# A graph network layer whose output is finished chunk by chunk inside the edge loop

## The chip, the cores and the metric

The kernel runs on one core of a Trainium2 chip. The metric is the device time of one execution in microseconds; for the kernel before it is the median of three runs.

## What is computed

There are N = 3125 nodes with 96 features and E = 103125 edges (src, dst), sorted by dst, each with 17 attributes. Cut to what matters:

```
h   = relu(layernorm(x))
w   = relu(edge_attr @ W1.T + b1) @ W2.T + b2          # per edge, 17 -> 96 -> 96
msg = w * h[src]                                       # per edge
agg = segment_sum(msg, dst)                            # per node, 33 edges on average
out = x + relu(h @ Ws.T + bs + agg @ Wn.T + bn)        # per node
```

All of it is fp32. The edge part is the bulk of the work: 806 tiles of 128 edges.

## The kernel before

**Tiling.** Four tiles of 128 edges make a block, four blocks a half, two halves a unit. There are 202 blocks: unit 0 is written out, units 1 to 24 are a hardware loop (`Fori`) on every engine, and two blocks (REST) are left for the end. Each engine has its own program, and a turn (`turn(u, s)`) is its share of block s of unit u; the engines are coupled by semaphores alone.

**Start.** x is loaded (node p * 25 + c in partition p, column c), normalised on VectorE, ScalarE and GpSimd together, stored to `h_rows` in device memory by SyncE (L263, L264), and split into three bf16 parts `h_part`. `hT` gets the transposed h with two rows of ones beneath it (L385, L789). VectorE casts the destinations, finds the first destination of each block (`base_b`) and counts destinations outside of their block's window of 32 nodes into `misfits`, the flag. Where the flag is above zero a general path does every tile again; all engines read the flag (`flag_on`, L214) near their end. With the reference's inputs it is zero.

**Loop.** For each half GpSimd waits for the half's indices and for the products of the half before last, whose buffer it overwrites, and issues 14 indirect DMAs (L299, `gather`), each of which brings the 128 rows h[src] of one tile. The last two tiles of each half don't go that way: VectorE builds one-hot "picks" (L692) and TensorE multiplies them with `h_part` (L510), and VectorE sums the parts (L711). TensorE transposes the attributes (L470), makes layer 1 (L478) and layer 2 (L485); ScalarE evacuates (L374, L380) and splits attributes (L362, L367). VectorE multiplies layer 2's result with the gathered rows (L703, `message`), makes the one-hot of the destinations (L718), and TensorE sums the messages over a window (L496, `scatter`), which VectorE adds into `aggT` at the window's place (L731, `aggregate`). TensorE's turn s does layer 1 of block s, layer 2 of s-1 and the scatter of s-2; VectorE's turn s does the product of s-1 and the addition of s-2. SyncE loads attributes, picks' indices and the gathers' indices (L253) of each half; the last of these waits until the gathers that used the buffer have landed.

**End.** Output column groups q = 0 to 4 hold five columns c each, that is, strided nodes. `own(q)` multiplies h with Ws into five banks of PSUM (L461), spread over the last turns. When all additions are done (`agg_done`), L591 multiplies a strided view of aggT with Wn on top of it, VectorE takes the ReLU and adds x (L848), and SyncE stores each group (L282).

Of the kernel before, what the change touches and what calls it, by code (L numbers as in the profile page):

```python
# [28 lines left out]
NQ = NC // 5  # L29
# [41 lines left out]
def gnn_layer(nc, x, src, src_rows, dst, attr, attr_rows, w1, w1_part, b1, w2, ws, wn, out):  # L71
# [6 lines left out]
    out_v = out.rearrange("(p c) f -> p c f", p=NP)  # L78
# [3 lines left out]
    with ExitStack() as ctx:  # L82
# [27 lines left out]
        hT = sb("hT", [D + 2, NC, NP])  # L110
# [8 lines left out]
        outside = sb("outside", [P, 2])  # L119
        misfits = sb("misfits", [1, 1], i32)  # L120

# [37 lines left out]
        w_in, dst_in, h_out, stored = (sem(n) for n in ("w_in", "dst_in", "h_out", "stored"))  # L159
# [25 lines left out]
        out_ps, out_ready = sem("out_ps"), sem("out_ready")  # L185
# [39 lines left out]
        ps_out = [ps_g[0], ps_g[1], ps_l1[0], ps_l1[1], ps_l2[0]]  # L225
        assert len(ps_out) == NQ

# [7 lines left out]
        def _(sp):  # L235
# [44 lines left out]
            for q in range(NQ):  # L280
                sp.wait_ge(out_ready, q + 1)
                sp.dma_start(out_v[:, 5 * q:5 * q + 5], h_sb[:, 5 * q:5 * q + 5]).then_inc(stored, 16)  # L282
            sp.wait_ge(stored, 16 * NQ)


        @block.gpsimd
        def _(pool):
# [3 lines left out]
            pool.iota(iota_i[:, :], [[1, SWEEP]], base=0, channel_multiplier=0).then_inc(iota_set, 1)  # L291
            pool.memset(aggT[:, :], 0.0).then_inc(agg_zero, 1)
# [46 lines left out]
        def _(act):  # L339
# [41 lines left out]

            def node_evacuate(i):
                act.wait_ge(node_ps, i + 1)
                n = min(4, NC - 4 * i)
                a.copy(hT[0:D, 4 * i:4 * i + n, :],  # L385
                       ps_g[i % 2][0:D, 0:n * NP].rearrange("p (c n) -> p c n", c=n)).then_inc(node_sb, 1)

            def turn(u, s, last=False):
# [13 lines left out]
                if early and 2 * s + 1 < NODE_TASKS:  # L402
                    node_evacuate(2 * s + 1)

# [3 lines left out]
            for s in range(UNIT):  # L408
# [7 lines left out]
                turn(0, s)  # L416
            with act.Fori(1, UNITS) as u:
                for s in range(UNIT):
                    turn(u, s)
            for s in range(REST):  # L420
                turn(UNITS, s, last=True)
            with act.If(flag_on(act) > 0):
# [15 lines left out]
        def _(pe):  # L438
# [18 lines left out]
            def own(q):  # L457


                for c in range(5):  # L460
                    mm(ps_out[q][0:NP, c * D:(c + 1) * D], hT[:, 5 * q + c, :], ws_sb[:, :],  # L461
                       start=(c == 0), stop=False)
# [88 lines left out]
            pe.wait_ge(own_rows, 1)  # L551
            for s in range(REST):
                turn(UNITS, s, last=True)
                if s == 0:
                    pe.wait_ge(evac_done, peg_before(UNITS, 0))
                    own(0)
                    own(1)
            layer2(UNITS, REST - 1)
            pe.wait_ge(relu_done, BLOCKS)
            own(2)  # L560
            scatter(UNITS, REST - 2)
            scatter(UNITS, REST - 1)
            own(3)
            pe.wait_ge(msg_done, BLOCKS - 1)
            own(4)
            with pe.If(flag_on(pe) > 0):
# [19 lines left out]
                pe.wait_ge(m_agg, SWEEPS * TILES)  # L586

            pe.wait_ge(agg_done, BLOCKS)
            for q in range(NQ):
                for c in range(5):  # L590
                    last = mm(ps_out[q][0:NP, c * D:(c + 1) * D], aggT[:, 5 * q + c:N:NC], wn_sb[:, :],  # L591
                              start=False, stop=(c == 4))
                last.then_inc(out_ps, 1)
# [3 lines left out]
        def _(dve):  # L597
# [42 lines left out]
            dve.wait_ge(iota_set, 3)  # L640
# [4 lines left out]
            v.tensor_copy(iota_f[:, :], iota_i[:, :]).then_inc(pick_done, 1)  # L645

# [10 lines left out]

            dve.wait_ge(whi_done, 1)
# [37 lines left out]
            def message(u, s):  # L696
# [5 lines left out]
                wait_count(dve, scat_done, b - 1)  # L702
                v.tensor_tensor(msg[s % 2][:, :, :],  # L703
# [29 lines left out]
            def turn(u, s, last=False):  # L733
# [43 lines left out]
            for s in range(UNIT):  # L777
# [5 lines left out]
                if s == 5:  # L783
                    dve.wait_ge(count_ps, 1)

                    v.tensor_scalar(misfits[:, :], ps_count, float(-PADS), None,
                                    ALU.add).then_inc(flag_ready, 1)
                if s == 6:
                    v.memset(hT[D:D + 2, :, :], 1.0).then_inc(own_rows, 1)  # L789
# [18 lines left out]
            with dve.If(flag_on(dve) > 0):  # L808

                dve.wait_ge(agg_done, BLOCKS)  # L810
# [33 lines left out]

            for q in range(NQ):
                dve.wait_ge(out_ps, q + 1)
                cs = slice(5 * q, 5 * q + 5)
                v.scalar_tensor_tensor(h_sb[:, cs, :], ps_out[q][0:NP, 0:5 * D].rearrange("p (c f) -> p c f", c=5),  # L848
                                       0.0, x_sb[:, cs, :], ALU.max, ALU.add).then_inc(out_ready, 1)
# [42 lines left out]
```

## Time and profile before

| | |
|---|---|
| median of three runs | 939.36 us (939.12 to 941.29) |
| span of the profiled execution | 937.5 us (its own time is not given beside the span) |
| TensorE busy | 782.7 us, 83% |
| TensorE weight loads, in parallel | 682.9 us, 73% |
| VectorE busy | 485.5 us, 52% |
| ScalarE busy | 311.0 us, 33% |
| GpSimd busy | 685.2 us, 73% |
| mean granted TensorE clock | 0.941 of full speed |

Busy is the time with an instruction in execution; register, branch, semaphore and DMA-issuing instructions aren't counted. The span runs from the first to the last instruction. PE is TensorE, PEld its weight loads, DVE VectorE, ACT ScalarE, POOL GpSimd, SP SyncE; a q behind an engine's name is its instruction queue. An fp32 matmul shows as two instructions, each with its weight load.

### The profile page before, as it was taken

To read this page: it belongs to the slowest core of one execution; us is meant where nothing else is said; L and a number is where in the kernel's file an instruction comes from. 1 tells how busy PE (TensorE), PEld (TensorE's weight loads), DVE (VectorE), ACT (ScalarE), POOL (GpSimd) and SP (SyncE) were. 2 spreads that over 40 slices of the span, in tenths; PEclk is the share of its full clock that TensorE was granted. 3 is DMA by queue.
4 is the path that set the end of the run, shared out by engine and by line. 5 is a ranking of instruction groups with operands and counts; after the bars stand their busy time and mean duration, and the time that the engine had idled before them with its cause. 6 is when DMAs were issued, how large, how long until landed. Compare 5 with 4: busy or idle time off the path is not lost.

```text
span 937.5 us, 22321 instructions
## 1 busy us (share of the span) xinstructions
PE 782.7 (83%) x6823; PEld 682.9 (73%) x6823; DVE 485.5 (52%) x2186; ACT 311.0 (33%) x530; POOL 685.2 (73%) x723
## 2 busy tenths in 40 slices
PE   0698887898888987888997898888987888987897
PEld 0587776787777776777786787777776777876787
DVE  7564555455555555554455455555555554554541
ACT  3633333333333333333233333333333333333320
POOL 4877777777777777777777777777777777777770
PEclk9889999989999999999799989999999999899995
DMA  5132222222222222222222222222232222222211
GB/s 155 38 64 53 52 63 50 52 63 50 52 63 50 52 63 51 51 63 51 50 63 50 52 63 50 52 63 50 52 63 51 51 63 50 51 63 52 50 41 52
DMA packets 46257, 53.11 MB, mean 57 GB/s; under 512 B 20635, under 2 KB 34038, under 8 KB 46244
## 3 DMA queue, kind: packets, MB, share of 16 engines
q0 software_dynamic: 22656, 34.84, 18.8%
q1 hardware_dynamic: 23588, 18.11, 6.6%
q8 instruction: 6, 0.10, 0.0%
q14 instruction: 7, 0.06, 0.0%
HBM read 50.50 MB, written 2.40 MB: 56 GB/s over the span
## 4 chain that ended last, share of the span: by engine, by line
POOL 62%; issue 23%; DMA 11%; PE 2%; POOLq 0%; SPq 0%; DVE 0%; ACT 0%; DVEq 0%
POOL gathered L299 62%; DMA gathered<-h_rows,idx 6%; DMA idx<-src_half 4%; PE ps_l L591 1%; DMA x_sb<-x_in 1%; PE ps_g L591 0%; PE ps_l L461 0%; DMA h_rows<-h_sb 0%; POOL tmp_n L309 0%; POOL h_sb L313 0%; SPq L253 0%; POOLq L82 0%; DVE stats L616 0%; POOLq L198 0%; PE ps_ag L496 0%
## 5 line engine op out<-in xcount | busy, mean ns | idle before, releaser
L299 POOL DMA_INDIRECT gathered<-h_rows,idx x708 | 676.8, 956 | 220.2 <-issue 215.5
L510 PE MATMUL ps_g<-h_part,pick 125*128 125x288 bf16 x2450 | 359.1, 300 | 0.0
L703 DVE TENSOR_TENSOR msg<-ps_l,gathered 128x384 f32<-128x384 f32 x202 | 112.6, 558 | 407.2 <-issue 292.4
L510 PEld LDWEIGHTS ps_g<-h_part,pick 125*128 125x128 bf16 x2450 | 248.8, 107 | 64.3
L374 ACT COPY stackT<-ps_t 122x512 bf16<-122x512 bf16 x202 | 118.2, 585 | 457.7 <-PE ps_t L470 453.1
L485 PEld LDWEIGHTS ps_l<-w_sb,relu 97*128 97x128 f32 x1616 | 217.7, 196 | 5.5
L485 PE MATMUL ps_l<-w_sb,relu 97*128 97x96 f32 x1616 | 212.8, 275 | 0.0
L692 DVE TENSOR_SCALAR pick<-srcx 125x256 bf16<-125x256 f16 x1250 | 204.8, 241 | 5.1
L496 PE MATMUL ps_ag<-hot,msg 128*96 128x32 f32 x1616 | 168.7, 249 | 44.5 <-DVE aggT L731 44.4
L496 PEld LDWEIGHTS ps_ag<-hot,msg 128*96 128x96 f32 x1616 | 159.3, 170 | 53.2 <-issue 52.0
L470 PE MATMUL ps_t<-ident_b,stack 128*122 128x128 bf16 x808 | 84.2, 228 | 82.3 <-DVE stack L671 80.6
L470 PEld LDWEIGHTS ps_t<-ident_b,stack 128*122 128x122 bf16 x808 | 75.1, 140 | 103.1 <-issue 94.5
L380 ACT ACTIVATE relu<-ps_l 96x512 f32<-96x512 f32 x202 | 120.3, 596 | 3.1 <-PE ps_l L478 3.1
L367 ACT CAST stack<-nat_r 128x816 bf16<-128x816 f32 x51 | 44.9, 879 | 124.7 <-DVE nat_r L665 124.7
L478 PE MATMUL ps_l<-stackT,w_s 122*96 122x512 bf16 x202 | 79.5, 394 | 0.0
L718 DVE TENSOR_TENSOR hot<-local,iota_f 128x128 f32<-128x128 f32 x202 | 60.1, 297 | 7.6 <-DVE srcx L679 4.0
L711 DVE TENSOR_REDUCE gathered<-ps_g 128x96 f32<-128x288 f32 x98 | 44.0, 449 | 5.5 <-PE ps_g L510 3.7
L362 ACT CAST stack<-nat 128x816 bf16<-128x816 f32 x51 | 45.3, 888 | 0.0
L731 DVE TENSOR_TENSOR aggT<-aggT,ps_ag 96x32 f32 x202 | 37.4, 185 | 1.7 <-PE ps_ag L496 1.4
L478 PEld LDWEIGHTS ps_l<-stackT,w_s 122*96 122x96 bf16 x202 | 25.8, 128 | 0.0
L665 DVE TENSOR_TENSOR nat_r<-nat,stack 128x272 f32<-128x272 f32 x51 | 22.1, 433 | 1.1 <-ACT stack L362 1.1
L671 DVE TENSOR_TENSOR stack<-nat_r,stack 128x272 bf16<-128x272 f32 x51 | 22.1, 433 | 0.0
(73 smaller groups left out, 125.3 us busy)
## 6 DMA issues: line engine op xcount, KB each, us to landing
gathered<-h_rows,idx POOLq DMA_INDIRECT x708, 2.5
nat<-attr_half SPq DMA_DIRECT2D x51, 136.0 KB
srcb<-src_rows SPq DMA_DIRECT2D x50, 125.0 KB
out_rows<-h_sb SPq DMA_DIRECT2D x5, 234.4 KB
idx<-src_half SPq DMA_DIRECT2D x51, 8.0 KB
x_sb<-x_in SPq DMA_DIRECT2D x2, 336.0 KB
h_rows<-h_sb SPq DMA_DIRECT2D x2, 336.0 KB
dst_sb<-dst_tiles SPq DMA_DIRECT2D x1, 408.0 KB, 5.3
```

What stands on the lines that cost most here:

```text
L299: pool.indirect_dma_start(g_sb[k][:, j, :], None, h_dram[:, :], bass.IndirectOffsetOnAxis(ap=idx_sb[k][:, j:j + 1], axis=0)).then_inc(gath ...
L362: a.copy(stack[k][:, :, 0:3 * ED].rearrange("p t (n f) -> p t n f", n=3), nat[k][:, :, :].unsqueeze(2).broadcast_to([P, HTILES, 3, ED])).t ...
L374: a.copy(stackT[s % 2][:, :], ps_t[0:KS, 0:BLOCK * TILE]).then_inc(copy_done, 1)
L380: a.activation(r_sb[s % 2][0:D, :], ps_l1[s % 2][0:D, :], ACT.Relu).then_inc(relu_done, 1)
L470: last = nc.tensor.transpose(ps_t[0:KS, j * TILE:(j + 1) * TILE], stack[s // HALF][:, (s % HALF) * BLOCK + j, :], ident_b[:, :])
L478: mm(ps_l1[s % 2][0:D, :], w1_s[:, :], stackT[s % 2][:, :], start=True, stop=True).then_inc(l1_done, 1)
L485: last = mm(ps_l2[s % 2][:, j * D:(j + 1) * D], r_sb[s % 2][:, j * TILE:(j + 1) * TILE], w2_sb[:, :], start=True, stop=True)
L496: last = mm(ps_ag[0:D, 0:WIN], msg[s % 2][:, j, :], hot[s % 2][:, j, :], start=(j == 0), stop=(j == BLOCK - 1))
L510: last = mm(ps[:, 0:NPARTS * D], pick[k][:, c, at * TILE:(at + 1) * TILE], h_part[:, c].rearrange("p n f -> p (n f)"), start=(c == 0), sto ...
L692: last = v.tensor_scalar(pick[k][:, c, cols], srcx[k][:, cols], float(c), None, ALU.is_equal)
L703: v.tensor_tensor(msg[s % 2][:, :, :], ps_l2[s % 2][:, 0:BLOCK * D].rearrange("p (j f) -> p j f", j=BLOCK), g_sb[k][:, q * BLOCK:(q + 1) * ...
L718: v.tensor_tensor(hot[s % 2][:, :, :], local[:, bass.ds(b * BLOCK, BLOCK)].unsqueeze(2).broadcast_to([P, BLOCK, WIN]), iota_f[:, 0:WIN].un ...
```

## The change

Output is now made in 25 chunks of 125 consecutive nodes. Since edges are sorted by destination, chunk c gets its last edges at about the end of unit c; in unit u = c + 1 of the loop it is finished. ScalarE copies the chunk's columns of hT in turn 2 (`own_copy`), VectorE its columns of aggT in turn 4 (`chunk`), TensorE does both products in turn 6 ahead of layer 2 of block 5 (`final`), VectorE takes ReLU and sum ahead of the product of block 5 (`finish`), and ScalarE issues the store in turn 7 (`store`). Chunk 24 is done behind the loop. The products share the PSUM bank of layer 2. For the sum x is loaded a second time, by rows, into x_sb. hT is laid out by node; the node copies write it with a stride. Blocks whose first destination lies in a chunk already copied are counted into the flag (`early`), and the general path ends with a loop of its own over the 25 chunks. L461, L591 and L848 of before go away. The core of the diff:

```
-    out_v = out.rearrange("(p c) f -> p c f", p=NP)
+    x_rows = x.rearrange("(c p) f -> p c f", p=NP)
...
-        hT = sb("hT", [D + 2, NC, NP])
+        hT = sb("hT", [D + 2, N])
+        hT_v = hT[0:D, :].rearrange("d (p c) -> d c p", c=NC)
...
-        ps_out = [ps_g[0], ps_g[1], ps_l1[0], ps_l1[1], ps_l2[0]]
+        ps_fin = ps_l2[(FINAL_S - 1) % 2][0:NP, BLOCK * D:(BLOCK + 1) * D]
```

SyncE, behind the stores of h_rows and at the end:

```
+            sp.dma_start(x_sb[0:112, :], x_rows[0:112, :]).then_inc(row_io, 16)
+            sp.dma_start(x_sb[112:NP, :], x_rows[112:NP, :]).then_inc(row_io, 16)
...
-            with sp.If(flag_on(sp) > 0):
+            flag = flag_on(sp)
+            sp.wait_ge(fin_done, NC)
+            sp.dma_start(out[(NC - 1) * NP:NC * NP, :], fin_sb[:, :]).then_inc(row_io, 16)
+            sp.wait_ge(row_io, 32 + 16 * NC)
+            with sp.If(flag > 0):
...
-            for q in range(NQ):
-                sp.wait_ge(out_ready, q + 1)
-                sp.dma_start(out_v[:, 5 * q:5 * q + 5], h_sb[:, 5 * q:5 * q + 5]).then_inc(stored, 16)
-            sp.wait_ge(stored, 16 * NQ)
```

GpSimd gets one more iota ahead of the memset of aggT. ScalarE:

```
+            def own_copy(c):
+                act.wait_ge(l2_done, UNIT * c + FINAL_S)
+                a.copy(own_chunk[:, :], hT[:, bass.ds(c * NP, NP)]).then_inc(own_done, 1)
...
+            def store(c):
+                act.wait_ge(fin_done, c + 1)
+                act.dma_start(out[bass.ds(c * NP, NP), :], fin_sb[:, :]).then_inc(row_io, 16)
...
             def turn(u, s, last=False):
...
+                if s == OWN_S and not (known(u) and u == 0):
+                    own_copy(u - 1)
+                if s == STORE_S and not (known(u) and u == 0):
+                    store(u - 1)
```

TensorE, in `layer2(u, s)` behind its waits, and at the end:

```
+            def final(c):
+                pe.wait_ge(own_done, c + 1)
+                mm(ps_fin, own_chunk[:, :], ws_sb[:, :], start=True, stop=False)
+                pe.wait_ge(chunk_done, c + 1)
+                mm(ps_fin, agg_chunk[:, :], wn_sb[:, :], start=False, stop=True).then_inc(fin_ps, 1)
...
+                if s == FINAL_S - 1 and not (known(u) and u == 0):
+                    final(u - 1)
...
             scatter(UNITS, REST - 1)
-            own(3)
-            pe.wait_ge(msg_done, BLOCKS - 1)
-            own(4)
-            with pe.If(flag_on(pe) > 0):
+            flag = flag_on(pe)
+            pe.wait_ge(msg_done, BLOCKS)
+            final(NC - 1)
+            with pe.If(flag > 0):
```

VectorE at the start, then `message` (behind its waits) and `turn`, then the end:

```
+            v.tensor_copy(lim[:, :], lim_i[:, :]).then_inc(early_done, 1)
...
+            dve.wait_ge(early_done, 1)
+            v.tensor_tensor(early[:, :], base_b[0:1, 0:BLOCKS], lim[0:1, UNIT - CHUNK_S + 1:UNIT - CHUNK_S + 1 + BLOCKS],
+                            ALU.is_lt).then_inc(early_done, 1)
+            dve.wait_ge(early_done, 2)
+            v.tensor_reduce(n_early[:, :], early[:, :], AX.X, ALU.add).then_inc(early_sum, 1)
...
+                if s == FINAL_S - 1 and not (known(u) and u == 0):
+                    finish(u - 1)
...
+                if s == CHUNK_S + 1 and not (known(u) and u == 0):
+                    dve.wait_ge(chunk_done, u)
                 if adds:
                     aggregate(qu, qs, at)
+                if s == CHUNK_S and not (known(u) and u == 0):
+                    chunk(u - 1)
...
+            def chunk(c):
+                dve.wait_ge(agg_done, UNIT * c + UNIT + CHUNK_S - 1)
+                dve.wait_ge(l2_done, UNIT * c + FINAL_S)
+                v.tensor_copy(agg_chunk[:, :], aggT[:, bass.ds(c * NP, NP)]).then_inc(chunk_done, 1)
...
+            def finish(c):
+                dve.wait_ge(fin_ps, c + 1)
+                dve.wait_ge(row_io, 32 + 16 * c)
+                v.scalar_tensor_tensor(fin_sb[:, :], ps_fin, 0.0, x_sb[:, bass.ds(c, 1), :].rearrange("p c f -> p (c f)"),
+                                       ALU.max, ALU.add).then_inc(fin_done, 1)
...
+            dve.wait_ge(agg_done, BLOCKS)
+            dve.wait_ge(fin_ps, NC - 1)
+            v.tensor_copy(agg_chunk[:, :], aggT[:, (NC - 1) * NP:NC * NP]).then_inc(chunk_done, 1)
+            flag = flag_on(dve)
+            finish(NC - 1)
+            with dve.If(flag > 0):
```

OWN_S, CHUNK_S, FINAL_S and STORE_S are 2, 4, 6 and 7.

## Rows read from the trace of the kernel before

**Rows 1.** The page: busy time of each engine, and the chain that ended last.

```profile
PE 782.7 (83%) x6823; PEld 682.9 (73%) x6823; DVE 485.5 (52%) x2186; ACT 311.0 (33%) x530; POOL 685.2 (73%) x723
...
POOL 62%; issue 23%; DMA 11%; PE 2%; POOLq 0%; SPq 0%; DVE 0%; ACT 0%; DVEq 0%
```

**Rows 2.** Start in order of time: start us, duration, engine, line, operation, [idle before].

```profile
15.91 0.43 SPq L264 DMA_DIRECT2D h_rows<-h_sb  x1
...
20.25 1.17 POOL L299 DMA_INDIRECT gathered<-h_rows,idx  x1 [4.77 <-DMA h_rows<-h_sb]
...
25.94 0.57 ACT L385 COPY hT<-ps_g 96x500 f32<-96x500 f32 x1 [0.25 <-PE ps_g L453]
...
29.60 0.56 DVE L703 TENSOR_TENSOR msg<-ps_l,gathered 128x384 f32<-128x384 f32 x1 [3.47 <-PE ps_l L485]
```

**Rows 3.** The last 30 us in order of time.

```profile
911.54 0.95 POOL L299 DMA_INDIRECT gathered<-h_rows,idx  x1 [0.30 <-issue]
...
915.50 1.13 PE L496 MATMUL ps_ag<-hot,msg 128*96 128x32 f32 x8 [1.13 <-DVE aggT L731]
...
916.76 0.18 DVE L731 TENSOR_TENSOR aggT<-aggT,ps_ag 96x32 f32 x1 [1.41 <-PE ps_ag L496]
920.57 4.77 PEld L591 LDWEIGHTS ps_g<-wn_sb,aggT 96*125 96x125 f32 x20
...
923.28 0.66 DVE L848 SCALAR_TENSOR_TENSOR h_sb<-ps_g,x_sb 125x480 f32<-125x480 f32 x1 [6.34 <-PE ps_g L591]
...
932.62 0.66 DVE L848 SCALAR_TENSOR_TENSOR h_sb<-ps_l,x_sb 125x480 f32<-125x480 f32 x1 [1.68 <-PE ps_l L591]
```

**Rows 4.** Waits over the span: who <- for what: us in total, times, longest.

```profile
DVE msg L703 <- issue: 292.4, 112, 3.7
POOL gathered L299 <- issue: 215.5, 707, 0.3
...
DVE msg L703 <- DMA gathered<-h_rows,idx: 61.6, 44, 3.6
```

**Rows 5.** One unit in the middle, in order of time.

```profile
496.93 1.03 PE L485 MATMUL ps_l<-w_sb,relu 97*128 97x96 f32 x8
...
500.32 0.56 DVE L703 TENSOR_TENSOR msg<-ps_l,gathered 128x384 f32<-128x384 f32 x1 [2.91 <-issue]
...
502.75 0.56 DVE L703 TENSOR_TENSOR msg<-ps_l,gathered 128x384 f32<-128x384 f32 x1 [0.26 <-DMA gathered<-h_rows,idx]
```

**Rows 6.** The chain that ended last, in the same unit: start us, us, what.

```profile
500.24 2.49 DMA gathered<-h_rows,idx
...
502.93 1.53 DMA idx<-src_half
```

**Rows 7.** Stretches: us, busy us of PE, PEld, DVE, ACT, POOL, PEclk, DMA share, GB/s.

```profile
0.00:16.00 16.00, 0.00 (x0) 0.00 (x0) 11.69 (x59) 5.65 (x14) 8.45 (x15) 1.00 0.66 177
...
916.00:921.00 5.00, 5.00 (x26) 5.00 (x26) 0.18 (x1) 0.00 (x0) 0.00 (x0) 0.50 0.01 2
```

**Rows 8.** Line L653: duration ns min/median/max, first and last start us, shapes.

```profile
L653 DVE CAST base_i<-base_b x1: 253/253/253, 18.1 to 18.1; 1x204 int32<-1x204 f32 x1
```

**Rows 9.** Lines L214 and L82 on the queues, columns as in rows 8.

```profile
L214 PEldq TENSOR_LOAD <-misfits x1: 488/488/488, 917.0 to 917.0; - x1
...
L82 POOLq DRAIN  x1: 20022/20022/20022, 898.4 to 898.4; - x1
...
L82 SPq COMPARE_BRANCH  x1: 38/38/38, 937.1 to 937.1; - x1
```

**Rows 10.** Two gathers and the VectorE instructions that run into them, in order of time.

```profile
31.56 2.64 DVE L794 TENSOR_TENSOR tmp_n<-h_sb,h_part 125x2400 f32<-125x2400 f32 x1
...
31.83 3.19 POOL L299 DMA_INDIRECT gathered<-h_rows,idx  x1 [0.30 <-issue]
...
483.05 1.05 DVE L692 TENSOR_SCALAR pick<-srcx 125x256 bf16<-125x256 f16 x7
483.57 0.94 POOL L299 DMA_INDIRECT gathered<-h_rows,idx  x1 [0.30 <-issue]
```

More of the change, by code:

```diff
@@ L28 @@
 NC = N // NP
-NQ = NC // 5
+OWN_S, CHUNK_S, FINAL_S, STORE_S = 2, 4, 6, 7
+LIMS = -(-(BLOCKS + UNIT) // UNIT)
 CHUNKS = [(0, 9), (9, 17), (17, NC)]
@@ L119, in gnn_layer @@
         outside = sb("outside", [P, 2])
+        lim_i = sb("lim_i", [1, LIMS * UNIT], i32)
+        lim = sb("lim", [1, LIMS * UNIT])
+        early = sb("early", [1, BLOCKS])
+        n_early = sb("n_early", [1, 1])
         misfits = sb("misfits", [1, 1], i32)
+        own_chunk = sb("own_chunk", [D + 2, NP])
+        agg_chunk = sb("agg_chunk", [D, NP])
+        fin_sb = sb("fin_sb", [NP, D])
         iota_i = sb("iota_i", [P, SWEEP], i32)
@@ L184, in gnn_layer @@
         peg_done, evac_done = sem("peg_done"), sem("evac_done")
-        out_ps, out_ready = sem("out_ps"), sem("out_ready")
+        row_io, early_done, early_sum = (sem(n) for n in ("row_io", "early_done", "early_sum"))
+        own_done, chunk_done, fin_ps, fin_done = (sem(n) for n in ("own_done", "chunk_done", "fin_ps", "fin_done"))
+        m_chunk, m_fin, m_out = (sem("m_" + n) for n in ("chunk", "fin", "out"))
         m_nat, m_idx, m_gather, m_t, m_copy, m_l1, m_relu, m_l2, m_msg, m_hot, m_scat, m_agg, m_dst, m_mask = (
@@ L279, in _ @@
                     load_tile(t)
-            for q in range(NQ):
-                sp.wait_ge(out_ready, q + 1)
-                sp.dma_start(out_v[:, 5 * q:5 * q + 5], h_sb[:, 5 * q:5 * q + 5]).then_inc(stored, 16)
-            sp.wait_ge(stored, 16 * NQ)
+                with sp.Fori(0, NC) as c:
+                    sp.wait_ge(m_out, c + 1)
+                    sp.dma_start(out[bass.ds(c * NP, NP), :], fin_sb[:, :]).then_inc(row_io, 16)
+                sp.wait_ge(row_io, 32 + 32 * NC)
         @block.gpsimd
@@ L384, in node_evacuate @@
                 n = min(4, NC - 4 * i)
-                a.copy(hT[0:D, 4 * i:4 * i + n, :],
+                a.copy(hT_v[:, 4 * i:4 * i + n, :],
                        ps_g[i % 2][0:D, 0:n * NP].rearrange("p (c n) -> p c n", c=n)).then_inc(node_sb, 1)
@@ L585, in _ @@
                     tile_step(t)
[L586 to L593, printed above, removed]
+                with pe.Fori(0, NC) as c:
+                    pe.wait_ge(m_chunk, 2 * c + 2)
+                    mm(ps_fin, own_chunk[:, :], ws_sb[:, :], start=True, stop=False)
+                    mm(ps_fin, agg_chunk[:, :], wn_sb[:, :], start=False, stop=True).then_inc(m_fin, 1)
         @block.vector
@@ L807, in _ @@
                 aggregate(b // UNIT, b % UNIT, window(b // UNIT, b % UNIT))
-            with dve.If(flag_on(dve) > 0):
-                dve.wait_ge(agg_done, BLOCKS)
+            dve.wait_ge(agg_done, BLOCKS)
[4 more added lines that the diff above has]
+            with dve.If(flag > 0):
+                dve.wait_ge(fin_done, NC)
                 masks = [0]
@@ L843, in _ @@
                     tile_step(t)
[L845 to L849, printed above, removed]
+                dve.wait_ge(m_agg, SWEEPS * TILES)
+                with dve.Fori(0, NC) as c:
+                    v.tensor_copy(own_chunk[:, :], hT[:, bass.ds(c * NP, NP)]).then_inc(m_chunk, 1)
+                    v.tensor_copy(agg_chunk[:, :], aggT[:, bass.ds(c * NP, NP)]).then_inc(m_chunk, 1)
+                    dve.wait_ge(m_fin, c + 1)
+                    dve.wait_ge(row_io, 32 + 16 * NC + 16 * c)
+                    v.scalar_tensor_tensor(fin_sb[:, :], ps_fin, 0.0,
+                                           x_sb[:, bass.ds(c, 1), :].rearrange("p c f -> p (c f)"),
+                                           ALU.max, ALU.add).then_inc(m_out, 1)
 def kernel(x, src, dst, edge_attr_17, L0_gnn_W1, L0_gnn_b1, L0_gnn_W2, L0_gnn_b2, L0_gnn_Ws, L0_gnn_bs,
```

27 lines of the change are left out of this document (10 added, 17 removed).

## The prediction

> **What bounds the kernel now.** I read the page first, then the start and the last 30 us in order of time, the table of waits, one unit in the middle with its chain, and last single instructions for their prices.
>
> The page has TensorE at 83% and GpSimd at 73%, which by itself points at TensorE. The chain that ended last says otherwise: GpSimd holds 62% of it and the gaps called "issue" 23% [rows 1]. The 708 gathers start at 20.25 us, the last one at 911.54 [rows 2, 3]: 891.3 / 707 = 1.26 us from one to the next, 0.94 of work and 0.30 of issue, and the waits name nothing but issue in front of a gather, 707 times [rows 4]. So GpSimd is saturated from 20 to 912 us although it counts as busy only 73%. The others follow it: the message product on VectorE (L703) waits 61.6 us for gathers by name and 292.4 us more as "issue" [rows 4]. These are gathers too, as one case shows: the product of 500.32 had its layer-2 result by 497.96 [rows 5]; two gathers before the one of 500.24, so at 497.74, the last tile of its block was issued, and a gather lands 2.49 after its start [rows 6], at 500.23. Together 354 us over 202 blocks, 1.75 us of slack per block.
>
> How late may the followers be before GpSimd feels it? The half whose last gather started at 500.24 is consumed by the product of 502.75 to 503.31 [rows 5, 6]; its buffer is wanted again 15 gathers later, at 500.24 + 15 x 1.25 = 519.0. Its new indices are issued at 502.93 and take 1.53, to 504.46 [rows 6]. The margins are 15.7 and 14.5 us.
>
> After 912 us the picture changes. The last gather lands at about 914, the last scatter runs from 915.50 to 916.63, the last addition ends at 916.94 [rows 3]. Then come the rest of the own products (L461), 50 instructions of the neighbour products (L591) on a TensorE at clock 0.50, that is 1.2 GHz [rows 7], five ReLU-sums and five stores, until 937.5. **20.6 us after the last addition are serial tail, and that is what the change can shorten.**
>
> **The change part by part, on the tail.** From behind the last gather it removes all 50 matmuls of L461 and L591 but two, four of five ReLU-sums and four fifths of the last store. What stays is chunk 24:
>
> - Last scatter and last addition: unchanged. The scatter waits for the addition of block 200, which VectorE makes behind the last product. TensorE has no own products left to do there; if its clock falls earlier for that, the scatter grows from 1.13 towards twice that. 0 to 1.1, I take 0.
> - Copy of the chunk of aggT, 96x125: the trace has no such copy. Nearest is the 1x204 cast, 0.253 [rows 8]; below it lies the 96x32 addition, 0.18, above it the 125x480 ReLU-sum, 0.66 [rows 3]. I take 0.25, with 0.05 ahead of it: 917.24.
> - Neighbour product: one matmul is two instructions. L591 starts to load at 920.57 and hands 10 instructions over at 923.28, 2.71 us; eight of them at 0.234 (the four later ReLU-sums follow within 9.34 us, 40 instructions) leave 0.84 for a pair with its handover [rows 3]. With 0.16 from semaphore to load: 918.24. The own product and the flag's load, 0.488 on TensorE's queue [rows 9], run during the addition and the copy; if the flag is read late they add up to 0.49 + 0.47. I take 0.
> - ReLU and sum, 125x96: between 0.18 (32 columns) and 0.66 (480) by width [rows 3], 0.18 + 64 x 0.48 / 448 = 0.25: 918.5.
> - Store of 48 KB: the 8 KB index load takes 1.53, a 48 KB gather 2.49 [rows 6], the last 240 KB store 937.1 - 933.28 = 3.8 [rows 3, 9]. I take 2.3, a little under the gather, which also generates its descriptors; ends 1.5 and 3.8: 920.8.
> - Closing: 937.5 less the branch behind the last store at 937.1, 0.4 [rows 9]: **921.2**. GpSimd's own drain, 898.4 + 20.0 = 918.4 [rows 9], lies below it.
>
> The tail falls by 937.5 - 921.2 = 16.3 us.
>
> **The change part by part, start and loop.**
>
> - The reload of x by rows, 1.2 MB, is issued by SyncE right behind the last h store (15.91). The gathers wait for the h stores and start at 20.25 [rows 2]. If the reload stands wholly in their way it costs what its bytes take at the 177 GB/s of the first 16 us [rows 7], 7 us; behind them in the same queue it costs nothing. It is issued after them, so I take 0.3. Later gathers may land slower, but the first product is at 29.60, eight gathers in, and waits for TensorE [rows 2].
> - Three small VectorE instructions at about 0.25 for the flag, with two self-waits: about 1 us before TensorE's first transposes. The added iota lies in the 4.77 us that GpSimd idles before 20.25. The seven node copies (L385, 0.57 [rows 2]) write with a stride now; at worst twice as long, 4 us. This delays unit 0's followers only, and the 14.5 us cover it: 0. Without that cover it would be 5.
> - Per unit of 35 us: ScalarE, 33% busy [rows 1], copies own_chunk and issues a store, some 0.4 as on SyncE [rows 2]. The store's wait for fin_done stands ahead of the next unit's stackT copy, but that copy needs transposes that come behind a scatter of the same product, so nothing new is late. TensorE gets two matmuls, at full clock half of 0.47 each, 0.5, ahead of layer 2 of block 5. VectorE gets 0.25 + 0.25 and a self-wait, 0.7. Behind the chunk stands block 4's product, behind finish block 5's product and its scatter. Each is below the 1.75 us of slack per block: 0. Uncovered they would be (0.5 + 0.7) x 24 = 29 us.
> - A port. The gather at 31.83 takes 3.19 us, not 0.94; the subtraction L794 had run from 31.56 to 34.20, and the gather ends 0.82 after it. The picks L692 run into the gather at 483.57 and leave it at 0.94 [rows 10]. So some VectorE instructions hold a gather until they end. A chunk copy or a finish may be one; it then costs at most its own 0.25, and only if it lies over a gather's start, 0.25 of every 1.25 us: 48 x 0.2 x 0.13 = 1.2 us, and 48 x 0.25 = 12 us if every one were hit in full. By the picks it costs nothing. I take 0.1. The Trainium skill ("SBUF — State Buffer", SBUF: two separate sides) has an fp32 copy within SBUF on VectorE lock GpSimd out from writing descriptors; by that rule the 24 chunk copies are of the holding kind.
>
> **Sum.** 921.2 + 0.3 + 0.1 = 921.6 for the span. The figures give no own time of the profiled execution beside its span of 937.5; the median of the runs, 939.36, stands 1.86 above it. 921.6 + 1.9 = **923.5 us**, 1.7% less.
>
> **The rivals.**
>
> 1. Forecast: the loop keeps GpSimd's pace, the tail is one chunk. Chance 0.80. Own range 921.0 (short store, scatter's clock kept, 2.5 less) to 927.5 (store 1.5, scatter and flag 1.0, start 1.5 more).
> 2. The reload holds up the h stores or the first gathers: up to 7 us, 930. For it: the same 16 engines carry both. Against: it is issued later, by the same queue. 0.07.
> 3. The port: copies and finishes hit gathers more often than by chance, since both are paced by gathers landing. Half of the 12 us: 929.5. Against: the picks hold nothing. 0.05. The skill's rule above speaks for it.
> 4. Slower: the followers no longer keep up. Place: VectorE's chunk and finish and TensorE's final, turns 4 to 6. It decides when a unit's added work exceeds its gather waits, 8 x 1.75 = 14 us, or when lateness beyond 14.5 us is never recovered; all 29 us uncovered give 923.5 + 29 = 952. It needs an unseen wait, such as a chunk taken a whole turn late. 0.05.
> 5. The change doesn't do its work: the flag comes out above zero and all 806 tiles are done again one at a time, 806 gathers at 2.5 us alone, 2 ms more. In the reference's sorted destinations the first of each block is at least 26 nodes past what the flag allows: 0.01.
> 6. Small waits in the loop, 0.6 to 0.7 us per unit, eat the 16 us: 939. The same slack speaks against it. 0.02.
>
> **The numbers.** Faster: 1 to 3, 0.92. Within 0.3%, about what a measurement here can tell from no change: 0.02. Slower: 0.06. The range leaves out 4 to 6 and the far ends of 2 and 3: 920.5 to 929.
>
> **What would show it.** Right: gathers still 1.26 us apart with only issue before them, the first near 20.5, the last near 911.9; after the last addition one pair of matmuls, one ReLU-sum and one store, 4.3 us to the end; L703 still idle for about 300 us behind gathers. Wrong: another wait than issue before a gather (4, 6), over 5 us more of busy time in L299 (3), a first gather past 22 us (2), more than 6 us from the last addition to the end (my prices of copy, pair and store).

## The result and the profile after

The changed kernel takes 924.08 us in the median of four runs (923.08 to 924.75), the kernel before, run on the same chip, 939.24: a ratio of 0.9837, 95% interval 0.9821 to 0.9853. The forecast was 923.5. The span of its profiled execution is 921.7 us against 937.5, where the sum had come to 921.6.

The page of the changed kernel, busy time and the gathers' group (columns: us busy, mean ns of one, idle before):

```profile
PE 791.5 (86%) x6823; PEld 689.7 (75%) x6823; DVE 490.7 (53%) x2234; ACT 319.1 (35%) x555; POOL 685.0 (74%) x724
...
L317 POOL DMA_INDIRECT gathered<-h_rows,idx x708 | 676.2, 955 | 220.9 <-issue 212.7
...
L815 DVE SCALAR_TENSOR_TENSOR fin_sb<-ps_l,x_sb 125x96 f32<-125x96 f32 x25 | 6.4, 258 | 74.0 <-issue 64.0
```

Its start, in order of time, against [rows 2]:

```profile
15.63 0.42 SPq L275 DMA_DIRECT2D h_rows<-h_sb  x1
...
16.10 0.72 SPq L276 DMA_DIRECT2D x_sb<-x_in  x1
...
16.86 3.66 SPq L277 DMA_DIRECT2D x_sb<-x_in  x1
...
20.69 1.17 POOL L317 DMA_INDIRECT gathered<-h_rows,idx  x1 [5.49 <-DMA h_rows<-h_sb]
...
26.48 1.08 ACT L413 COPY hT<-ps_g 96x500 f32<-96x500 f32 x1 [0.25 <-PE ps_g L488]
```

And its end, against [rows 3]:

```profile
911.44 0.94 POOL L317 DMA_INDIRECT gathered<-h_rows,idx  x1 [0.30 <-issue]
...
914.23 0.56 DVE L737 TENSOR_TENSOR msg<-ps_l,gathered 128x384 f32<-128x384 f32 x1 [1.61 <-DMA gathered<-h_rows,idx]
...
915.42 1.46 PE L533 MATMUL ps_ag<-hot,msg 128*96 128x32 f32 x8 [1.82 <-DVE aggT L765]
...
917.01 0.18 DVE L765 TENSOR_TENSOR aggT<-aggT,ps_ag 96x32 f32 x1 [1.74 <-PE ps_ag L533]
917.23 0.22 DVE L862 COPY agg_chunk<-aggT 96x125 f32<-96x125 f32 x1
917.51 0.49 PEld L497 LDWEIGHTS ps_l<-wn_sb,agg_chunk 96*125 96x125 f32 x2 [0.34 <-DVE agg_chunk L862]
...
918.28 0.26 DVE L815 SCALAR_TENSOR_TENSOR fin_sb<-ps_l,x_sb 125x96 f32<-125x96 f32 x1 [0.82 <-PE ps_l L497]
918.56 0.34 SPq L284 DMA_DIRECT2D out_rows<-fin_sb  x1
```

The last gather starts at 911.44, where it started at 911.54 before; between the last addition, which ends at 917.01 + 0.18 = 917.19, and the end stand 921.7 - 917.19 = 4.5 us instead of 20.6. The whole gain is there. The loop paces as before: (911.44 - 20.69) / 707 = 1.26 us per gather, and what stands in front of the gathers is this (who <- for what: us in total, times, longest):

```profile
POOL gathered L317 <- issue: 212.7, 698, 0.3
...
POOL gathered L317 <- DVE msg L737: 2.7, 9, 0.3
```

Nine gathers name the product on VectorE. None of these nine gaps is longer than the usual 0.3 us, so they cost nothing that can be seen.

### The profile page after: what moved, and what is told of

Read it like the earlier page. It is cut to its first block, busy times and chain, and to the rows that moved or that the text cites. A ratio compares the mean times of both kernels' runs of the same rounds, so it can differ in the third digit from the quotient of the medians.

```text
span 921.7 us, 22664 instructions
## 1 busy us (share of the span) xinstructions
PE 791.5 (86%) x6823; PEld 689.7 (75%) x6823; DVE 490.7 (53%) x2234; ACT 319.1 (35%) x555; POOL 685.0 (74%) x724
## 4 chain that ended last, share of the span: by engine, by line
POOL 48%; issue 23%; PE 13%; DMA 12%; DVE 3%; DVEq 1%; POOLq 0%; SPq 0%; ACT 0%
POOL gathered L317 47%; DMA gathered<-h_rows,idx 7%; PE ps_g L547 5%; DMA idx<-src_half 4%; PE ps_l L522 4%; PE ps_ag L533 2%; PE ps_t L505 1%; DVE msg L737 1%; PE ps_l L513 1%; DVEq L758 1%; DMA x_sb<-x_in 1%; DVE stack L703 0%; DMA h_rows<-h_sb 0%; POOL tmp_n L327 0%; DVE gathered L745 0%
## 5 line engine op out<-in xcount | busy, mean ns | idle before, releaser
L317 POOL DMA_INDIRECT gathered<-h_rows,idx x708 | 676.2, 955 | 220.9 <-issue 212.7
L547 PE MATMUL ps_g<-h_part,pick 125*128 125x288 bf16 x2450 | 367.7, 305 | 0.0
L547 PEld LDWEIGHTS ps_g<-h_part,pick 125*128 125x128 bf16 x2450 | 252.5, 109 | 68.2
L737 DVE TENSOR_TENSOR msg<-ps_l,gathered 128x384 f32<-128x384 f32 x202 | 112.4, 556 | 306.7 <-issue 141.4
L522 PEld LDWEIGHTS ps_l<-w_sb,relu 97*128 97x128 f32 x1616 | 221.9, 201 | 5.4 <-ACT relu L398 0.2
L522 PE MATMUL ps_l<-w_sb,relu 97*128 97x96 f32 x1616 | 219.4, 281 | 0.0
L533 PE MATMUL ps_ag<-hot,msg 128*96 128x32 f32 x1616 | 171.8, 251 | 24.6 <-DVE aggT L765 23.7
L533 PEld LDWEIGHTS ps_ag<-hot,msg 128*96 128x96 f32 x1616 | 163.4, 174 | 31.8 <-issue 29.9
L505 PEld LDWEIGHTS ps_t<-ident_b,stack 128*122 128x122 bf16 x808 | 77.4, 144 | 98.7 <-issue 89.7
L815 DVE SCALAR_TENSOR_TENSOR fin_sb<-ps_l,x_sb 125x96 f32<-125x96 f32 x25 | 6.4, 258 | 74.0 <-issue 64.0
```

The costliest lines, as they stand in the source:

```text
L317: pool.indirect_dma_start(g_sb[k][:, j, :], None, h_dram[:, :], bass.IndirectOffsetOnAxis(ap=idx_sb[k][:, j:j + 1], axis=0)).then_inc(gath ...
L505: last = nc.tensor.transpose(ps_t[0:KS, j * TILE:(j + 1) * TILE], stack[s // HALF][:, (s % HALF) * BLOCK + j, :], ident_b[:, :])
L522: last = mm(ps_l2[s % 2][:, j * D:(j + 1) * D], r_sb[s % 2][:, j * TILE:(j + 1) * TILE], w2_sb[:, :], start=True, stop=True)
L533: last = mm(ps_ag[0:D, 0:WIN], msg[s % 2][:, j, :], hot[s % 2][:, j, :], start=(j == 0), stop=(j == BLOCK - 1))
L547: last = mm(ps[:, 0:NPARTS * D], pick[k][:, c, at * TILE:(at + 1) * TILE], h_part[:, c].rearrange("p n f -> p (n f)"), start=(c == 0), sto ...
L737: v.tensor_tensor(msg[s % 2][:, :, :], ps_l2[s % 2][:, 0:BLOCK * D].rearrange("p (j f) -> p j f", j=BLOCK), g_sb[k][:, q * BLOCK:(q + 1) * ...
```

## The experiments

Each ratio is to the kernel before on the same chip, and chips differ: the kernel before takes 939.24 us on the chip of the changed kernel, 942.49 on that of the first four experiments, and 938.87, 939.10 and 939.03 on the others. Spans are those of the one execution that was profiled. Four executions of one kernel have spans 1.6 us apart (the changed kernel, 921.2 to 922.8) or up to 3 (the kernel with one column, 921.2 to 924.2). So a difference of a microsecond or two between two spans shows nothing by itself; where it matters, medians of the same chip or the traces' own times stand beside it.

**The tail alone.** The kernel before with one of 25 output columns made; the other 24 are left out of the output.

```
-            for q in range(NQ):
-                for c in range(5):
-                    last = mm(ps_out[q][0:NP, c * D:(c + 1) * D], aggT[:, 5 * q + c:N:NC], wn_sb[:, :], ...
+            mm(ps_out[4][0:NP, 4 * D:5 * D], aggT[:, NC - 1:N:NC], wn_sb[:, :], start=False, stop=True)
```

> The kernel before with 24 of its 25 output columns left out (own product, neighbour product, ReLU-sum and store of one column only), so its loop has none of the new work, and its tail is one column. It is the changed kernel without its in-loop and start work. Theory (the tail was all there was to gain, the loop work is covered): span as the changed kernel's 921.7 less 0.7 us for the first gather, which came that much later there relative to the last h store, so 921.0, median about 923. Rival (the loop work costs time that a gain elsewhere hid): clearly below, 915 or less. Rival (part of the gain came from the loop): above 924.

Span 921.2, ratio 0.9818 (0.9801 to 0.9834). The expected 921.0 was met. By the spans the changed kernel, which makes the 24 other columns too, needs 0.5 us more; by the ratios it needs 1.8 us more, with intervals that overlap. The closest comparison is with the next experiment, run on the same chip: it has all of the work in the loop and takes 925.35 us in the median, this one 925.04. What the loop's work costs is seen best in the gathers' own times (start of the first and the last gather in us, and the distances):

| kernel | first gather | last gather | between them | last gather's start to the end |
|---|---|---|---|---|
| before | 20.25 | 911.54 | 891.3 | 25.9 |
| changed | 20.69 | 911.44 | 890.8 | 10.2 |
| before, one column | 20.32 | 911.73 | 891.4 | 9.5 |
| changed, x reloaded later | 19.79 | 911.31 | 891.5 | 10.4 |

With the work in the loop the 707 steps take no longer than without it, within 0.8 us. The 0.5 us of the spans are made up of a start that is 0.4 later, a loop that is 0.6 shorter, and a tail that is 0.7 longer, since the one column is multiplied straight from aggT, without the copy of a chunk.

**The reload of x, later.**

```
-            sp.dma_start(x_sb[0:112, :], x_rows[0:112, :]).then_inc(row_io, 16)
-            sp.dma_start(x_sb[112:NP, :], x_rows[112:NP, :]).then_inc(row_io, 16)
...
                 turn(0, s)
+                if s == 5:
+                    act.dma_start(x_sb[0:112, :], x_rows[0:112, :]).then_inc(row_io, 16)
+                    act.dma_start(x_sb[112:NP, :], x_rows[112:NP, :]).then_inc(row_io, 16)
```

> The changed kernel with the reload of x issued by ScalarE in turn 5 of unit 0 instead of by SyncE behind the h stores. Theory (the reload costs only what it delays the semaphore of the h stores, 5.06 us from the last h store's issue to the first gather against 4.34 before): first gather back at 4.3 us behind the last h store, span 0.7 us lower, 921.0. Rival (the reload costs nothing, the 0.7 us are scatter): 5.0 us again. Rival (the reload also slowed the first gathers or the loop): more than 1.5 us lower.

```profile
15.62 0.43 SPq L275 DMA_DIRECT2D h_rows<-h_sb  x1
...
19.79 1.17 POOL L315 DMA_INDIRECT gathered<-h_rows,idx  x1 [4.60 <-DMA h_rows<-h_sb]
```

The first gather starts 4.17 us after the last h store. In the six traces with the reload behind the stores this distance is 4.74 to 5.15, in the eight without it 4.08 to 4.34: the reload costs the start 0.4 to 1.1 us. The end didn't follow, and the expected 921.0 was missed: the last gather starts at 911.31, 0.13 earlier than in the changed kernel, the span is 921.7 and the ratio 0.9822 (0.9805 to 0.9838). An effect of this size drowns in the loop's own scatter.

**More work for TensorE.** 8, 24 or 48 unused matmuls a unit ahead of the chunk's product:

```
                 if s == FINAL_S - 1 and not (known(u) and u == 0):
+                    pe.wait_ge(own_done, u)
+                    for _ in range(8):
+                        mm(ps_fin, own_chunk[:, :], ws_sb[:, :], start=True, stop=True)
                     final(u - 1)
```

> The changed kernel with eight more matmuls of the own product's shape in each unit's turn 6 on TensorE, 0.24 us each at full clock, 1.9 us a unit, 46 us in all. By the prediction's slack (14 us of gather waits a unit) and by TensorE's idle time (14% of 35 us, 4.9 a unit) they are both covered: no change, 922 to 924.5 span. If TensorE were already the bound: +46 us, 968.

> As before with 24 more matmuls, 5.8 us a unit, 138 us in all. By the prediction's threshold (a unit's added work against its 14 us of gather waits on VectorE, or 14.5 us of lateness) still covered: no change, under 925. Rival (the threshold is TensorE's idle time, 4.9 us a unit, since TensorE is the second engine to saturate): the unit grows by 5.8 - 4.9 = 0.9 us or more, once the 14.5 us of lateness are used up: 940 to 1000, and gathers then wait for products.

> 48 extra matmuls a unit, 11.6 us, 278 us in all. By the kernel with 24 of them TensorE is busy 115 of 120 us at full clock, 33.6 of a unit's 35.1, so 1.5 us are left and 5.8 more are asked for: the unit grows by 4.3 us, less the lateness of 14.5 us that is free once: 24 x 4.3 - 14.5 = 89 us, span about 1015, and gathers wait for products. By the prediction's threshold of rival 4 (14 us of gather waits a unit) it would be still covered, below 935.

Twenty-four of them, 48 instructions, take 5.38 us at full clock, 0.224 each and not 0.24:

```profile
512.14 5.38 PE L522 MATMUL ps_l<-ws_sb,own_chunk 98*125 98x96 f32 x48
```

| extra matmuls a unit | us added by 0.224 each | span | ratio (95%) | mean clock |
|---|---|---|---|---|
| 0 | 0 | 921.7 | 0.9837 (0.9821, 0.9853) | 0.928 |
| 8 | 43 | 924.1 | 0.9844 (0.9828, 0.9861) | 0.962 |
| 24 | 129 | 929.1 | 0.9863 (0.9846, 0.9879) | 0.989 |
| 48 | 258 | 1006.5 | 1.0725 (1.0692, 1.0758) | 0.990 |

What 8 and 24 cost is small, and its size is uncertain: 2.4 and 7.4 us by the spans against the changed kernel on another chip, 2.1 and 4.3 by the medians against the kernel with the later reload on their own chip (927.44 and 929.63 against 925.35), 0.7 and 2.4 by the ratios. The span with 8 is inside the expected 922 to 924.5, the one with 24 above the expected 925.

The stretch from 140 to 860 us, about 20 units, of the changed kernel, the one with 24 and the one with 48 (columns as in rows 7):

```profile
140.00:860.00 720.00, 640.10 (x5610) 559.37 (x5609) 380.63 (x1766) 246.32 (x434) 544.93 (x575) 0.94 0.26 56
```

```profile
140.00:860.00 720.00, 688.97 (x6517) 628.72 (x6514) 376.94 (x1756) 246.09 (x431) 546.21 (x571) 1.00 0.26 56
```

```profile
140.00:860.00 720.00, 720.00 (x6857) 672.22 (x6855) 358.34 (x1627) 229.37 (x397) 503.71 (x527) 1.00 0.24 51
```

With 24 TensorE is busy 689 of 720 us and not yet the bound, though the changed kernel had only 80 us idle in this stretch and 20 x 5.38 = 108 were added: busy time grew by 49 alone. The clock went from 0.94 to 1.00 with the denser work. That can have given back up to 43 us (at 0.94 some 12% of the 720 us ran at half clock, 86 us, half of which are saved); where the other 16 went stays open. With 48 TensorE has no idle time, and the waits name what the gathers then stand for:

```profile
POOL gathered L317 <- issue: 207.8, 682, 0.3
...
POOL gathered L317 <- DVE msg L740: 73.0, 24, 4.0
```

The last gather starts 71.1 us later than in the changed kernel, at 982.56. The other 13.7 of the 84.8 us stand behind it: from its start to the end it is now 23.9 us instead of 10.2, because the followers run late. The prediction had this margin as 14.5.

Neither of my two thresholds of the slack held. The 4.9 us a unit from TensorE's idle share were too low, as 5.4 cost a few us in all; the 14 us from VectorE's waits were too high, as 10.8 cost 84.8. What came near was the unit's 35.1 us less TensorE's work at full clock, by which the expectation for 48 was made: 89 us more foreseen, 84.8 measured. That it came so near is partly luck. The extra matmuls are shorter than the expectation took them, and the 14.5 us of lateness that it took off as free are paid behind the last gather.

In the two traces the gathers themselves are longer: of these two groups the first is of the kernel with 24, the second of the one with 48.

```profile
L317 POOL DMA_INDIRECT gathered<-h_rows,idx x708 | 682.9, 965 | 220.9 <-issue 212.8 <-DMA h_rows<-h_sb 5.3 <-DVE msg L740 2.7
```

```profile
L317 POOL DMA_INDIRECT gathered<-h_rows,idx x708 | 681.8, 963 | 286.4 <-issue 207.8 <-DVE msg L740 73.0 <-DMA h_rows<-h_sb 5.3
```

With 24 that is 682.9 - 676.2 = 6.7 us of the 7.4 by which the profiled executions differ. 26 gathers take over 1 us in the changed kernel, 63 in this one. Such a one in the kernel with 24:

```profile
201.92 0.43 DVE L706 TENSOR_TENSOR stack<-nat_r,stack 128x272 bf16<-128x272 f32 x1
202.09 1.08 POOL L317 DMA_INDIRECT gathered<-h_rows,idx  x1 [0.30 <-issue]
```

The gather starts while L706 runs and ends 203.17 - 202.35 = 0.82 us after it, the same distance as in [rows 10]. In this kernel 49 gathers start while L706 or L714 (the steps that write `stack` and `srcx`) runs on for more than 0.12 us. Of these, 47 end 0.81 to 0.82 us after that instruction, and together the 49 are 6.0 us longer than 0.944 each. The changed kernel has 12 such gathers, 0.1 us longer in all. So the cost is VectorE's, whose turns now fall on other moments of the gathers.

**The port.** One long VectorE instruction a unit behind the chunk's copy, once a copy, once a product of two tiles:

```
                 v.tensor_copy(agg_chunk[:, :], aggT[:, bass.ds(c * NP, NP)]).then_inc(chunk_done, 1)
+                v.tensor_copy(tmp_n[0:D, :, :].rearrange("p c f -> p (c f)"), hT[0:D, 0:NC * D])
```

```
+                v.tensor_tensor(tmp_n[0:D, :, :].rearrange("p c f -> p (c f)"), hT[0:D, 0:NC * D],
+                                hT[0:D, 600:600 + NC * D], ALU.mult)
```

> The changed kernel with one long fp32 copy within SBUF on VectorE behind each chunk copy (96x2400 from hT into a scratch tile), 24 in all, each longer than the 1.25 us between two gathers' starts, so every one lies over a start. In the changed kernel's trace the short chunk copies lay over a gather's start four times and that gather was not longer. If copies hold gathers (rival 3, and the Trainium skill's rule on fp32 copies, SBUF - State Buffer, SBUF: two separate sides): 24 gathers held for 0.5 to 2 us each, 12 to 50 us in all, span 934 to 970. If they hold none: gathers keep 0.94, span 921 to 924, and VectorE's extra 1.3 to 2.6 us a unit is covered.

> As the one with the long copy, but with a tensor_tensor multiply of two fp32 tiles in SBUF of the same size, like the two at the start of the kernel that held a gather for 2.25 and 1.8 us. Theory (two inputs from SBUF hold a gather until they end): 24 instructions of about 2.6 us, each holding one gather for 1.3 to 2.5 us: 31 to 60 us more, span 953 to 982. Rival (the two at the start were slowed by something else): no change, 921 to 924.

Spans 945.7 and 976.4; ratios 1.0082 (1.0057 to 1.0107) and 1.0404 (1.0371 to 1.0437). GpSimd's busy time rises from 685.0 to 708.5 and to 739.5, by 23.5 and 54.5, and the spans by 24.0 and 54.7: both hold gathers, and both spans lie in the ranges expected. First the kernel with the copy, then the one with two inputs:

```profile
156.89 1.70 POOL L317 DMA_INDIRECT gathered<-h_rows,idx  x1 [0.30 <-issue]
156.94 0.22 DVE L809 COPY agg_chunk<-aggT 96x125 f32 x1
157.08 1.40 DVE L810 COPY tmp_n<-hT 96x2400 f32<-96x2400 f32 x1
```

```profile
123.21 2.65 DVE L810 TENSOR_TENSOR tmp_n<-hT 96x2400 f32<-96x2400 f32 x1
123.68 3.07 POOL L317 DMA_INDIRECT gathered<-h_rows,idx  x1 [0.31 <-issue]
```

The gather ends 158.59 - 158.48 = 0.11 us after the copy, but 126.75 - 125.86 = 0.89 after the product of two tiles. These are two moments of a gather, and where the VectorE instruction begins decides which of them it meets. First a copy that begins ahead of a gather, then a product that begins within one:

```profile
590.35 1.40 DVE L810 COPY tmp_n<-hT 96x2400 f32<-96x2400 f32 x1
590.50 2.07 POOL L317 DMA_INDIRECT gathered<-h_rows,idx  x1 [0.30 <-issue]
```

```profile
272.25 0.94 POOL L317 DMA_INDIRECT gathered<-h_rows,idx  x1 [0.30 <-issue]
...
272.68 2.65 DVE L810 TENSOR_TENSOR tmp_n<-hT 96x2400 f32<-96x2400 f32 x1
273.50 2.65 POOL L317 DMA_INDIRECT gathered<-h_rows,idx  x1 [0.30 <-issue]
```

Right at its start both hold a gather. Five of the 24 copies begin 0.04 to 0.47 us ahead of one, and it ends 0.82 after the copy. All 24 products run over the start of one, and it ends 0.81 to 0.82 after the product in 21 cases, 0.90 to 1.01 in three. Towards its end only the copy holds it. The other 19 copies begin 0.19 to 0.44 into a gather, and it ends 0.12 after the copy; the 24 products begin 0.19 to 0.78 into a gather, and that one takes its usual 0.94 or 0.95 in 23 cases (0.97 in one). The change's own copies last 0.22. Where one begins early in a gather it is over before that gather's last tenth of a microsecond, and the two that begin 0.10 ahead of one end 0.12 to 0.13 into it, without effect; so they cost nothing. For the copy the Trainium skill ("SBUF — State Buffer", A bandwidth-pool intuition that's wrong (but worth ruling out)) has the same release, about 115 ns after VectorE's end; the trace agrees with 0.12 for the 19 copies that begin within a gather. One pair from the changed kernel:

```profile
575.87 0.95 POOL L317 DMA_INDIRECT gathered<-h_rows,idx  x1 [0.30 <-issue]
575.92 0.22 DVE L809 COPY agg_chunk<-aggT 96x125 f32 x1
```

None of the gathers under its 24 copies took over 0.98 us. Most copies begin 0.05 to 0.3 us into a gather, as VectorE is itself released by gathers that land.

**A shorter tail.** On top of the late reload: two real tiles instead of four in the last block, its one-hot and the addition of block 200 ahead of its product, the own product ahead of the last scatter, the neighbour product straight from aggT, and four unused matmuls against TensorE's idling. The second kernel reads the flag on VectorE behind the last addition.

```
+            pe.wait_ge(own_done, NC)
+            for j in range(4):
+                mm(ps_g[1][0:NP, 0:D], own_chunk[:, :], ws_sb[:, :], start=True, stop=True)
+            mm(ps_end, own_chunk[:, :], ws_sb[:, :], start=True, stop=False)
+            scatter(UNITS, REST - 1, 2)
+            pe.wait_ge(agg_done, BLOCKS)
+            mm(ps_end, aggT[:, (NC - 1) * NP:NC * NP], wn_sb[:, :], start=False, stop=True).then_inc(fin_ps, 1)
```

> The changed kernel with what its tail still holds taken apart: x reloaded late by ScalarE; last block with its two real tiles only (product and scatter); its one-hot and the addition of block 200 ahead of its product; own product of chunk 24 ahead of the last scatter; neighbour product straight from aggT without a copy; four unused matmuls ahead of the last scatter, so that TensorE does not idle there. From the rows of the changed kernel: product 0.25 less, one-hot and addition behind it 0.48, scatter from 1.46 to 0.4 at full clock 1.0 less, copy 0.27, pair 0.2, reload 0.7: 2.9 us less, span 918.8. If the clock falls all the same: the scatter of four instructions takes 0.73, 0.5 us less gained, 919.3. Rival (the store and the gather's landing are all that counts): over 921.

> The kernel with the shortened tail, but VectorE reads the flag behind the last addition instead of ahead of the last product. In the one before, three queue steps for the flag (0.31, 0.19 and 0.02 us, from 913.55 to 914.14) and their gaps stood between the landing of the last gather (started at 910.69, so 913.4 at 2.7) and the last product at 914.29. Theory (the flag's load was on the path): product 0.7 to 0.9 us earlier against the last gather's start, 2.8 us behind it instead of 3.6, the load hidden under TensorE's last pair; span 919.5. Rival (the gather itself landed late): 3.6 us again, span 920.4.

Spans 920.4 and 921.3, ratios 0.9825 (0.9793 to 0.9857) and 0.9835 (0.9820 to 0.9849): nothing that can be told from the changed kernel. Both expectations failed (918.8 to 919.3, and 919.5). The second kernel's end:

```profile
911.07 0.94 POOL L318 DMA_INDIRECT gathered<-h_rows,idx  x1 [0.30 <-issue]
...
912.28 1.39 PE L537 MATMUL ps_ag<-hot,msg 128*96 128x32 f32 x8 [1.80 <-DVE aggT L774]
...
913.48 1.98 PE L600 MATMUL ps_g<-ws_sb,own_chunk 98*125 98x96 f32 x8
913.80 0.18 DVE L774 TENSOR_TENSOR aggT<-aggT,ps_ag 96x32 f32 x1 [1.47 <-PE ps_ag L537]
914.56 0.36 DVE L746 TENSOR_TENSOR msg<-ps_l,gathered 128x192 f32<-128x192 f32 x1 [0.57 <-issue]
```

The product still starts 3.49 us behind the last gather, where the first of the two kernels had 3.60. Whether the flag had been on its path stays open, as another wait took its place: the product now stands behind the addition of block 200 and the lookup of the last window, and the addition behind a scatter that ran at half clock, 1.39 us. The four unused matmuls (L600) ran at half clock too, 1.98 us, and delayed the last scatter to 915.67. In the first kernel they ran faster,

```profile
912.91 1.20 PE L600 MATMUL ps_g<-ws_sb,own_chunk 98*125 98x96 f32 x8 [0.15 <-issue]
```

and the clock was 0.50 from 914.0 on all the same. So they neither raised the clock nor kept it up, and in the second kernel they stood in the way.

**Fewer gathers.** In the runs above GpSimd sets the loop and TensorE has room. So three tiles a half by picks in one half of each unit, with the tail of the last kernel: `PEG = (3, 2)` and `PEG = (2, 3)` instead of `(2, 2)`; then the kernel before with `(2, 3)`.

> That kernel with three tiles instead of two by picks in the first half of each unit, so that GpSimd issues 27 gathers a unit instead of 28, TensorE does 25 more pick matmuls (3.6 us) and VectorE 25 longer picks. If GpSimd's count alone sets the loop: 24 or 25 gathers less at 1.25, 31 us less, span 889. TensorE by the runs with extra matmuls: 27.8 us of work a unit at full clock plus 3.6 makes 31.4 of 33.85, covered if the clock stays near 1.00. Rival (the followers can't keep up, since the longer picks and the third evacuation lengthen each turn's round between TensorE and VectorE as well): gathers wait for products, and the span is anywhere above 895, up to no gain.

> The same with the third picked tile in the second half of each unit, where TensorE also has the final pair of the chunk. GpSimd's count is the same, so with covered followers the span is again 889; if the half's own work matters rather than the unit's, this one is slower than the one before, by up to 0.5 us a unit, 12 us.

> The kernel before, without the chunks, with the third picked tile in the second half of each unit. In the kernel with chunks and a shortened tail this took the span from 921.3 to 892.9, 28.4 less. Theory (gathers times 1.25 us set the loop of both kernels, and the tail is a term of its own): 937.5 - 28 = 909, the tail still 20 us. Rival (the third pick pays only with the chunks' work in the loop, as that keeps TensorE busier and its clock up): clearly above 912, and a granted clock clearly below the 0.988 of the one with chunks.

| kernel | span | median | ratio to before (95%) |
|---|---|---|---|
| chunks, (3, 2) | 894.8 | 895.60 | 0.9535 (0.9521, 0.9550) |
| chunks, (2, 3) | 892.9 | 894.72 | 0.9527 (0.9513, 0.9542) |
| before, (2, 3) | 906.1 | 907.86 | 0.9672 (0.9656, 0.9688) |

The chunked versions are the fastest, (2, 3) 4.7% below before; between (3, 2) and (2, 3) the intervals overlap. The loop of (2, 3) and that of before with (2, 3), 140 to 860 us:

```profile
140.00:860.00 720.00, 681.93 (x6280) 596.63 (x6279) 429.88 (x1838) 255.41 (x443) 545.81 (x572) 1.00 0.27 60
```

```profile
140.00:860.00 720.00, 680.01 (x6207) 592.09 (x6205) 419.40 (x1803) 252.12 (x424) 545.42 (x573) 0.99 0.27 59
```

One gather less a unit takes 28.4 us off the kernel with chunks and short tail (921.3) and 31.4 off the kernel before. The rival of the last experiment fell: without chunks the span is 906.1, not above 912, and the clock 0.99 in this stretch (0.972 over the whole span, 0.988 with chunks). That (2, 3) might be the slower of the two fell as well. The expected 889 was missed by 6 and 4 us. In the trace of (2, 3) with chunks the gathers are longer again, 961 ns in the mean for 955, which makes 4 us over 683 of them:

```profile
L318 POOL DMA_INDIRECT gathered<-h_rows,idx x683 | 656.5, 961 | 212.4 <-issue 204.5
```

Chunks are worth 906.1 - 892.9 = 13.2 us here, not 15.8. By the two traces the tail that they save is a little shorter (from the last gather's start to the end 23.8 us without and 9.0 with them, for 25.9 and 10.2), and the last gather starts 1.6 us later with chunks (883.95 for 882.34), half of it from the first gather's later start.

## Why the prediction was right, and where a step missed

**The bound.** GpSimd from the first gather to the last, TensorE's 83% no bound: shown by 129 us of extra TensorE work for 7.4 us of span at the most, and by 28 us for one gather less a unit. The gathers' busy time is 676.2 us for 676.8 before.

**The tail, by its terms.** Copy 0.22 for 0.25; semaphore and pair 918.28 - 917.45 = 0.83 for 1.0; ReLU-sum 0.26 for 0.25; store 0.34 to issue and 2.3 more, 2.6 for 2.3; closing 0.5 for 0.4. The scatter was taken at 1.13 and took 1.46, at half clock all through; its 0.3 us lie inside the stated 0 to 1.1. Sum behind the last addition 4.5 for 4.3: three terms came out a little high or low and partly cancel. The store's wait:

```profile
SPq L286 <- DMA out_rows<-fin_sb: 2.3, 1, 2.3
```

**The start.** The reload was taken at 0.3 and is 0.4 to 1.1, so this term was too small; here 5.06 us from store to gather instead of 4.34. In the sum it is made up for by the loop, 0.5 us shorter between the same gathers, which is scatter and not foreseen. The node copies did become twice as long, 1.08 us, and no gather waited for it.

**The loop at 0.** Shown by the gathers' own times: 890.8 us from the first to the last, for 891.3 in the kernel before and 891.4 with one column. The waits of VectorE for gathers, L737 and L815 together, are 141.4 + 79.4 + 64.0 + 9.2 = 294 us, about the 300 foreseen; 60 us of the slack are used. That the ones called issue are gathers too rested on one case in the prediction. In the kernel before the trace has the landing of 250 of the 708 gathers, and 49 of the 112 products in question start 0.08 us after one of these; the other 63 remain an inference.

```profile
DVE msg L737 <- issue: 141.4, 57, 3.2
...
DVE msg L737 <- DMA gathered<-h_rows,idx: 79.4, 56, 3.1
...
DVE fin_sb L815 <- issue: 64.0, 21, 3.3
...
DVE fin_sb L815 <- DMA gathered<-h_rows,idx: 9.2, 3, 3.1
```

**Two steps missed, without effect on the number.** "By the picks it costs nothing": the one case of [rows 10] says nothing about an fp32 copy, which does hold gathers, 24 us for 24 long ones, and not even enough about picks, as 13 of the 100 gathers that start in the changed kernel while one runs on for over 0.12 us take more than 1 us. That the copies cost nothing came from their length and their place in a gather, which the prediction hadn't worked out: in part luck. And "when a unit's added work exceeds its gather waits, 14 us": VectorE's waits are no measure of what TensorE can take; 10.8 us a unit were too much.

## What to carry to other kernels

Find the engine whose queue never waits, and count its instructions: that count times their spacing is the loop, whatever the busy shares say. Here taking one of 28 away was worth more than all the rest. Work behind its last instruction is a tail to be moved into the loop, where it is free as long as the engines that take it keep slack; measure that slack by adding unused work to the engine in question. Lateness of the followers isn't free: it comes back behind the last instruction. Reordering the last few microseconds moved waits about here and gained nothing that could be measured.

## What the runs showed of the hardware beyond what I expected

- In the loop of the changed kernel TensorE's granted clock is 0.94, some of the time 1.2 GHz; with 24 more matmuls a unit, or a third picked tile, it is 1.00, 2.4 GHz throughout. So 108 us of added matmuls cost 49 us of busy time in that stretch. Four matmuls at the end neither kept the clock up nor brought it back.
- VectorE can hold an indirect DMA's issue on GpSimd at two moments. A product of two fp32 tiles in SBUF and an fp32 copy both do so at its start, if they begin ahead of it; it then ends 0.82 us after them ([rows 10], 21 of the 24 products and five of the 24 copies). Shorter steps do the same (47 gathers under L706 and L714). About 0.8 us into it only the copy does, and it ends 0.12 us after the copy. One page of the Trainium skill ("SBUF — State Buffer", Who interferes with whom) infers that a tensor_tensor doesn't stall the generation of descriptors. The trace agrees for a gather that has run for 0.19 us or more when the product begins, 0.94 or 0.95 us in 23 of 24 cases; the gather behind it is held nevertheless, and 24 products made the kernel 54.7 us longer. Why the two kinds differ there isn't shown.
- An indirect DMA's issue was lengthened by shifting VectorE against it, without a wait shown anywhere: 6.7 us over 708 gathers, visible only in their mean, 965 ns for 955.
